# TensorE's instruction order in a batched cross-attention and a mixture of experts: transposes between single projection matmuls, and projections dealt out four or eight a head

## The chip, the cores and the metric

One core of one Trainium2 chip. The metric is the device time of one execution in microseconds (us), the median of several runs of the same kernel on the same chip. Lower is better.

## The reference

The layer takes 32 batches of 112 tokens with 512 channels and a context of 375 rows for each batch. It is a cross-attention with 16 heads of 32 channels and then a feed-forward block with eight experts, of which each token takes two. The query and the output projection quantize their input per token to 8 bit integers; key and value projections are plain fp32.

```
q = w8a8(layernorm(x), wq, bq);  k = ctx @ wk.T + bk;  v = ctx @ wv.T + bv
o = softmax(q @ k.T / sqrt(32) + mask) @ v            # 16 heads of 32
x = x + w8a8(o, wo, bo)                               # quantized per token
h = layernorm(x); top 2 of softmax(h @ router.T), shares normed to 1
x = x + sum over the two experts: share * (silu(h @ gate.T) * (h @ up.T)) @ down.T
```

The hidden width of an expert is 352.

## The kernel before, in words

The program has four parts in a row: weights are prepared (quantized and transposed), `attention` runs over the 32 batches, `route` sorts the tokens into tiles of 128 slots by expert, and `experts` runs over 63 tiles. The change touches the TensorE program of `attention` and of `experts`.

Precise fp32 products are built from fp32r parts: a value is split into a high and a low part, and high x high, high x low and low x high are summed. So each projection of a context takes three matmuls for each 128 channels.

**Attention.** It is a software pipeline over iterations. In iteration `it` TensorE does the scores, transposes and value products of batch `it`, the key and value projections and the query path of batch `n = it + 1`, the output path of batch `m = it - 1`, and the router's logits of batch `m2 = it - 2`. Each iteration is written as 16 heads, with fixed places for all else:

- Head h transposes the probs of head h - 2 (three matmuls with the identity, L563; at heads 0 and 1 those of the last heads of the batch before), then does the score of head h (one matmul, L555), then its share of the projections.
- Projections are 28 steps of three matmuls, 84 in all: seven units (four of K with 376 columns, L590; three of V with 512 columns, L595), each of four steps. Head h takes the steps from 28h/15 to 28(h + 1)/15, so none, three or six matmuls a head; head 15 has none. Two PSUM banks are used in turn, so a unit starts when the one two before it has been read out (`unit_out`).
- The short pieces stand in a row at the end of their head: four transposes of h2_s at head 4, four router products at head 5 (L626), four bf16 transposes of x_int at head 6, four products with wq at head 7 (L637), four transposes of q_tok at head 9, four of out_ts at head 11, four bf16 ones of o_int at head 13 (all L602), four products with wo at head 15 (L655). Value products (L575) stand at the end of heads 2, 6, 10 and 14.

The other engines follow the same 16 heads with orders of their own. VectorE (DVE) reads the score of head h, adds the mask and takes the extreme (L465), then does what else stands at that head: y at head 0 (L470), the second layer norm at heads 2 and 3 (L474 to L481, h_s), k_lo at heads 3, 5, 7, 9 (L490), x_int_t at head 6, q_tok at head 8 (L498), q_lo at 10 (L502), o_tok and its maximum at 11 (L526, L530), the quantization of o at 12 (L444 to L450) and of x at 14, and the read-out of V at 11, 13, 15 (L509). ScalarE (ACT) copies the transposed probs out (L386), splits K (L409), takes Exp (L393) and at head 9 q_hi, at 10 c_hi, at 12 w_hi. GpSimd (POOL) adds the bias to q_tok (L358), and has the pieces of the layer norms and the low parts of context and weights. SP issues the DMAs that stack K and Q into tiles of 96 rows for the scores.

The waits which the change moves or meets are: `softmaxed` before the transposes of probs; `q_biased` before the transposes of q_tok; `ln2` before those of h2_s; `o_steps` before those of o_int; `q_out`, `out_t_out`, `r_out` before a reuse of the bank `misc`.

**Experts.** For tile t TensorE does half of the gate and up matmuls of tile t (12 of 352 columns, L1068), three transposes of the activations `a` of tile t - 1 (L1086), four transposes of the gathered rows of tile t + 1 (L1092), the other 12 gate and up matmuls, and nine matmuls of 512 columns with the down weights for tile t - 1 (L1101).

Of the kernel before, what the change touches and what calls it, by code (L numbers as in the profile page):

```python
# [12 lines left out]
H = 16  # L13
# [147 lines left out]
def attention(nc, W, x, ctx_t, mask, x1, h2):  # L161
# [17 lines left out]
    KDMAS, QDMAS = 12, 12  # L179

    with ExitStack() as ctx:
# [365 lines left out]
        def _(pe):  # L547
# [10 lines left out]
            def turn_probs(b, h):  # L558
                k = b * H + h
                need(pe, softmaxed, k + 1)  # L560
                need(pe, turned_out, k - 1)
                for l in range(LT):
                    mm = pe.transpose(turn[h % 2][0:LC, l * N:(l + 1) * N], probs[:, h % DS, l * LC:(l + 1) * LC],  # L563
                                      W["ident"][0:N, 0:N])
                mm.then_inc(turned, 1)
# [14 lines left out]
            def project(n, q, u, t):  # L580

                if u == 0 and t == 0:
                    need(pe, c_lo_made, n + 1)
                    need(pe, c_hi_made, n + 1)
                if t == 0:
                    need(pe, unit_out, UNITS * n + u - 1)
                bank = proj[(q + u) % 2]
                if u < KT:
                    for w, c in (("wk_hi", c_hi), ("wk_hi", c_lo), ("wk_lo", c_hi)):
                        mm = pe.matmul(bank[:, 0:LP], W[w][:, t, 128 * u:128 * u + 128], c[:, q, t, :],  # L590
                                       start=(t == 0 and w == "wk_hi" and c is c_hi), stop=(t == KT - 1 and w == "wk_lo"))
                else:
                    l = u - KT
                    for w, c in (("wv_hi", c_hi), ("wv_lo", c_hi), ("wv_hi", c_lo)):
                        mm = pe.matmul(bank[0:LC, :], c[:, q, t, l * LC:(l + 1) * LC], W[w][:, t, :],  # L595
                                       start=(t == 0 and w == "wv_hi" and c is c_hi), stop=(t == KT - 1 and c is c_lo))
                if t == KT - 1:
                    mm.then_inc(unit_made, 1)

            def turn_to_misc(src, ident, dst, rows, cols):  # L600
                for t in range(KT):
                    mm = pe.transpose(dst[0:cols, t * rows:(t + 1) * rows], src(t), ident)  # L602
                return mm

            def body(it, par, inside=False):
                has_m2, has_m, has_a, has_n, has_nn, _ = stages(it, inside)
                n, m, m2, nn = it + 1, it - 1, it - 2, it + 2
                p, q = par % 2, (par + 1) % 2
                for h in range(H):
                    if h < 2 and has_m:  # L610
                        turn_probs(m, H - 2 + h)
                    if h >= 2 and has_a:
                        turn_probs(it, h - 2)
                    if has_a:
                        scores(it, par, h)
# [3 lines left out]
                    if h == 4 and has_m2:  # L619
                        need(pe, ln2, 3 * m2 + 3)  # L620
                        need(pe, o_out, 3 * m2 + 3)
                        turn_to_misc(lambda t: h2_s[:, 128 * t:128 * t + 128], W["ident"][0:N, 0:N], misc, N, 128).then_inc(r_made, 1)
                    if h == 5 and has_m2:
                        need(pe, r_out, 2 * m2 + 1)
                        for t in range(KT):
                            mm = pe.matmul(misc[0:N, 0:8], h2_t[:, t, :], W["router"][:, t, :], start=(t == 0), stop=(t == KT - 1))  # L626
                        mm.then_inc(r_made, 1)
                    if h == 6 and has_n:
                        need(pe, ln1, 8 * n + 8)
                        need(pe, q_out, 3 * n)  # L630
                        if has_m2:
                            need(pe, r_out, 2 * m2 + 2)
                        turn_to_misc(lambda t: x_int[:, 128 * t:128 * t + 128], W["ident16"][0:N, 0:N], misc16, N, 128).then_inc(q_made, 1)
                    if h == 7 and has_n:
# [4 lines left out]
                    if h == 9 and has_n:  # L639
                        need(pe, q_biased, n + 1)  # L640
                        turn_to_misc(lambda t: q_tok[:, 128 * t:128 * t + 128], W["ident"][0:N, 0:N], misc, N, 128).then_inc(q_made, 1)
                    if h == 11 and has_m:
                        need(pe, out_t_out, m + 1)
                        if has_n:
                            need(pe, q_out, 3 * n + 3)
                        if has_m2:
                            need(pe, r_out, 2 * m2 + 2)
                        turn_to_misc(lambda t: out_ts[:, t, :], W["ident"][:, :], misc, 128, N).then_inc(o_made, 1)
                    if h == 13 and has_m:
                        need(pe, o_steps, 6 * m + 6)  # L650
                        turn_to_misc(lambda t: o_int[:, 128 * t:128 * t + 128], W["ident16"][0:N, 0:N], misc16, N, 128).then_inc(o_made, 1)
                    if h == 15 and has_m:
                        need(pe, o_out, 3 * m + 2)
                        for t in range(KT):
                            mm = pe.matmul(misc[0:N, :], o_int_t[:, t, :], W["wo_int"][:, t, :], start=(t == 0), stop=(t == KT - 1))  # L655
                        mm.then_inc(o_made, 1)
# [247 lines left out]
def experts(nc, W, R, h2, weights_by_token, out):  # L904
# [10 lines left out]
    FK = [min(128, F - 128 * k) for k in range(FT)]  # L915
    with ExitStack() as ctx:
# [33 lines left out]
        def exists(t, inside):  # L950
            return inside or 0 <= t < NT
# [95 lines left out]
        def _(pe):  # L1047
# [16 lines left out]
            def gate_and_up(t, par, place, steps):  # L1064
                for k in steps:
                    for h, w in ((h_hi, "gate_up_hi"), (h_hi, "gate_up_lo"), (h_lo, "gate_up_hi")):
                        for i, ps in enumerate((gate_ps[par], up_ps[par])):
                            mm = pe.matmul(ps[:, 0:F], h[:, par, 128 * k:128 * k + 128],  # L1068
                                           R[w][:, bass.ds(place * (KT * F2) + (k * F2 + i * F), F)],
                                           start=(k == 0 and h is h_hi and w == "gate_up_hi"), stop=(k == KT - 1 and h is h_lo))  # L1070
                return mm

            def body(t, half, par, inside=False):
                other = 1 - par
                expert, place1 = experts_of(t, par, inside)
                if exists(t, inside):
                    place = expert % 2
                    pe.wait_ge(R["weights_ready"], expert + 1)
                    need(pe, h_lo_made, t + 1)
                    need(pe, act_made, t - 1)  # L1080
                    gate_and_up(t, par, place, range(KT // 2))
                if exists(t - 1, inside):
                    need(pe, act_made, t)
                    need(pe, a_lo_made, t - 1)
                    for k in range(FT):
                        mm = pe.transpose(a_ps[:, 128 * k:128 * k + 128], a[:, other, 128 * k:128 * k + 128], W["ident"][:, :])  # L1086
                    mm.then_inc(a_turned, 1)
                if exists(t + 1, inside):
                    need(pe, rows_in[other], 16 * ((par + 1) // 2 + half + 1))
                    need(pe, h_lo_made, t + 1)  # L1090
                    for k in range(KT):
                        mm = pe.transpose(h_ps[:, 128 * k:128 * k + 128], rows[:, other, 128 * k:128 * k + 128], W["ident"][:, :])  # L1092
                    mm.then_inc(h_turned, 1)
                if exists(t, inside):
                    gate_and_up(t, par, place, range(KT // 2, KT)).then_inc(gated, 1)
# [83 lines left out]
```

## Time and profile before

| | us |
|---|---|
| median of three runs | 1616.57 (1613.74 to 1618.61) |
| profiled execution, its own time | 1616.73 |
| its span, first to last instruction | 1615.0 |
| TensorE busy (PE) | 1501.2 |
| TensorE weight loads busy (PEld) | 1310.1 |
| VectorE busy (DVE) | 899.4 |
| ScalarE busy (ACT) | 881.5 |
| GpSimd busy (POOL) | 660.9 |

PE rows are matmuls and PEld rows the weight loads that go ahead of them. A PE record is longer than the step from one matmul to the next, since matmuls are pipelined, so steps are read from starts. Where the timeline merges equal instructions into one row (x3), it gives the start of the first and the time until the last has ended. Attention takes the span from about 62 to 1100 us, routing from there to about 1165, experts the rest.

### The profile page before, as it was taken

Reading aid. Unit: us, or ns where it says so; the run is one execution under the profiler, and the core shown is the slowest. Engines: PE = TensorE matmul, PEld = TensorE weight load, DVE = VectorE, ACT = ScalarE, POOL = GpSimd, SP = SyncE. Lnnn points to the kernel's source line nnn. Section 1 sums busy time; section 2 is a strip of 40 time slices with the busy share of each in tenths; the row PEclk is TensorE's granted clock in tenths of the full one; section 3 lists DMA queues with packets and bytes.
Section 4 is the critical chain, followed back from the end, with each engine's and each line's share of the span. In section 5 each row is a group of like instructions: output and inputs, shape, how many; then the busy total and the mean of one; then the engine's idle time right before and its main releaser. Section 6 shows DMA issues by size and latency. Waiting matters only on the chain. (4 is left out here: it accounts for less than half of the span.)

```text
span 1615.0 us, 40110 instructions
## 1 busy us (share of the span) xinstructions
PE 1501.2 (93%) x11594; PEld 1310.1 (81%) x11595; DVE 899.4 (56%) x2365; ACT 881.5 (55%) x2097; POOL 660.9 (41%) x671
## 2 busy tenths in 40 slices
PE   2899999999999999999999999983399999999896
PEld 2778888888888888888888888872299999999895
DVE  6557666766676667666776667654722222222221
ACT  2467667676767676676667667761033333333232
POOL 4233334333343234333333343323555555656453
PEclk9999999999999999999999999996599999999998
DMA  5567777677767776777677767763537766666643
GB/s 175 143 168 194 209 204 193 180 224 207 188 177 222 203 194 179 212 201 205 181 199 208 207 183 189 198 168 129 171 67 186 186 155 144 150 152 127 157 78 48
DMA packets 220125, 281.09 MB, mean 174 GB/s; under 512 B 83569, under 2 KB 164977, under 8 KB 220081
## 3 DMA queue, kind: packets, MB, share of 16 engines
q1 hardware_dynamic: 203952, 247.24, 54.4%
q0 software_dynamic: 16128, 33.30, 11.8%
q8 instruction: 23, 0.38, 0.1%
q14 instruction: 22, 0.17, 0.0%
HBM read 118.31 MB, written 66.17 MB: 114 GB/s over the span
## 5 line engine op out<-in xcount | busy, mean ns | idle before, releaser
L465 DVE CUSTOM_DVE_ANT_0 probs<-score,neg_mask 112x375 f32<-112x375 f32 x512 | 279.9, 547 | 262.2 <-PE score L555 260.7
L393 ACT ACTIVATE probs<-probs,neg_max 112x375 f32<-112x375 f32 x512 | 312.2, 610 | 185.8 <-DVE neg_max L465 183.3
L386 ACT ACTIVATE probs_t<-turn 125x336 f32<-125x336 f32 x512 | 225.0, 440 | 110.1 <-PE turn L563 110.1
L563 PE MATMUL turn<-ident,probs 112*125 112x112 f32 x1536 | 265.0, 281 | 2.9 <-ACT probs L393 2.9
L563 PEld LDWEIGHTS turn<-ident,probs 112*125 112x125 f32 x1536 | 222.7, 188 | 38.0 <-issue 14.1
L555 PE MATMUL score<-k_stack,q_stack 96*112 96x376 f32 x512 | 208.4, 407 | 5.9 <-DMA q_stack<-q_lo 5.5
L590 PE MATMUL proj<-ctx_hi,wk_hi 128*128 128x376 f32 x512 | 175.6, 343 | 1.9 <-PEq L29 1.1
L590 PE MATMUL proj<-ctx_hi,wk_lo 128*128 128x376 f32 x512 | 171.9, 336 | 0.0
L590 PE MATMUL proj<-ctx_lo,wk_hi 128*128 128x376 f32 x512 | 171.9, 336 | 0.0
L1031 DVE TENSOR_TENSOR a_lo<-a_ps,a_hi 128x384 fp32r<-128x384 f32 x63 | 35.1, 558 | 244.4 <-ACT a_hi L1006 244.4
L595 PE MATMUL proj<-wv_lo,ctx_hi 128*125 128x512 f32 x384 | 151.7, 395 | 0.0
L595 PE MATMUL proj<-wv_hi,ctx_hi 128*125 128x512 f32 x384 | 151.5, 395 | 0.0
L595 PE MATMUL proj<-wv_hi,ctx_lo 128*125 128x512 f32 x384 | 151.4, 394 | 0.0
L355 POOL TENSOR_SCALAR neg_mask<-neg_mask 112x375 f32<-112x375 f32 x32 | 16.8, 525 | 292.1 <-DMA neg_mask<-mask 292.1
L371 POOL TENSOR_TENSOR ctx_lo<-ctx_stage,ctx_hi 128x1504 fp32r<-128x1504 f32 x31 | 106.5, 3436 | 58.7 <-ACT ctx_hi L430 58.7
L989 POOL DMA_INDIRECT out<-y_rows,scatter_idx x63 | 101.9, 1618 | 57.5 <-POOL scatter_idx L985 51.6
L376 POOL TENSOR_TENSOR w_lo<-w_raw,w_hi 128x1056 fp32r<-128x1056 f32 x32 | 79.0, 2469 | 71.8 <-ACT w_hi L435 71.8
L590 PEld LDWEIGHTS proj<-ctx_hi,wk_hi 128*128 128x128 f32 x512 | 97.4, 190 | 8.3 <-issue 1.5
L1019 ACT ACTIVATE y_rows<-y_ps,row_share 128x512 f32<-128x512 f32 x63 | 43.5, 691 | 106.7 <-PE y_ps L1101 83.5
L575 PE MATMUL out_t<-probs_t,v 125*32 125x112 f32 x3072 | 100.7, 264 | 0.5 <-ACT probs_t L386 0.5
L590 PEld LDWEIGHTS proj<-ctx_lo,wk_hi 128*128 128x128 f32 x512 | 97.6, 191 | 0.0
L575 PEld LDWEIGHTS out_t<-probs_t,v 125*32 125x32 f32 x3072 | 69.6, 110 | 34.3 <-issue 29.9
(198 smaller groups left out, 3419.9 us busy)
## 6 DMA issues: line engine op xcount, KB each, us to landing
k_stack<-k_hi SPq DMA_DIRECT2D x512, 94.0 KB, 2.2
k_stack<-k_lo SPq DMA_DIRECT2D x256, 94.0 KB, 2.3
ctx_stage<-ctx_t SPq DMA_DIRECT2D x32, 750.0 KB, 5.3
q_stack<-q_hi SPq DMA_DIRECT2D x256, 56.0 KB, 2.0
w_raw<-gate_up_t SPq DMA_DIRECT2D x32, 352.0 KB, 3.1
gate_up_dram_hi<-w_hi SPq DMA_DIRECT2D x32, 352.0 KB, 5.5
gate_up_dram_lo<-w_lo SPq DMA_DIRECT2D x32, 352.0 KB, 5.9
gate_up_hi<-gate_up_dram_hi SPq DMA_DIRECT2D x16, 704.0 KB, 4.9
```

Source lines behind the costliest of these rows:

```text
L371: pool.tensor_tensor(c_lo[:, par % 2, :, :], stage[:, :, :], c_hi[:, par % 2, :, :].bitcast(F32), ALU.subtract).then_inc(c_lo_made, 1)
L376: pool.tensor_tensor(w_lo[:, :], w_raw[:, :], w_hi[:, :].bitcast(F32), ALU.subtract).then_inc(w_lo_made, 1)
L386: act.activation(probs_t[:, h % RING_T, :, :], turn[h % 2][0:LC, 0:LT * N].rearrange("p (l n) -> p l n", l=LT), ACT.Copy).then_inc(turned_ ...
L393: act.activation(probs[:, h % DS, :], probs[:, h % DS, :], ACT.Exp, bias=neg_max[:, par % 2, h:h + 1], scale=-1.0, accum_out=total[:, par ...
L465: dve.tensor_tensor_reduce(probs[:, h % DS, :], score[h % 2][0:N, 0:L], neg_mask[:, p, :], 1.0, BIG, ALU.add, ALU.min, neg_max[:, p, h:h + ...
L555: pe.matmul(score[h % 2][0:N, 0:LP], q_st[:, par % 2, h, :], k_st[:, h, :], start=True, stop=True).then_inc(scored, 1)
L563: mm = pe.transpose(turn[h % 2][0:LC, l * N:(l + 1) * N], probs[:, h % DS, l * LC:(l + 1) * LC], W["ident"][0:N, 0:N])
L575: mm = pe.matmul(out_t[QUARTER * i:QUARTER * i + QUARTER, g * N:(g + 1) * N], v[:, par % 2, l, QUARTER * h:QUARTER * h + QUARTER], probs_t ...
L590: mm = pe.matmul(bank[:, 0:LP], W[w][:, t, 128 * u:128 * u + 128], c[:, q, t, :], start=(t == 0 and w == "wk_hi" and c is c_hi), stop=(t = ...
L595: mm = pe.matmul(bank[0:LC, :], c[:, q, t, l * LC:(l + 1) * LC], W[w][:, t, :], start=(t == 0 and w == "wv_hi" and c is c_hi), stop=(t == ...
L989: pool.indirect_dma_start(out, bass.IndirectOffsetOnAxis(ap=si[par][:, 0:1], axis=0), y[:, par, :], None, compute_op=ALU.add).then_inc(sca ...
L1019: act.activation(y[:, other, :], y_ps[other][:, 0:C], ACT.Copy, scale=share[:, other:other + 1]).then_inc(y_made, 1)
```

## The change

In attention, the transposes of a row (and the router's products) no longer stand side by side; each stands alone with one projection matmul behind it, also the three transposes of probs at the start of each head. For that the projections are counted in single matmuls: a table `FIRST` gives each head four or eight of the 84, eight where four short operations stand, and each call names which of the head's matmuls it issues. At head 9 and in others the first transpose stands after the score and one projection matmul; at head 6 and 11 directly after the score; at head 13 after two. Products with wo go between the transposes at head 15. In experts, 6 gate and up matmuls go first instead of 12, then each transpose is followed by one, then the last 11.

The computation is the same. The diff, cut to its core:

```diff
+    FIRST = [0, 4, 8, 12, 16, 24, 32, 40, 44, 48, 56, 60, 68, 72, 80, 84, 84]
+    assert FIRST[H] == 3 * KT * UNITS
...
-            def project(n, q, u, t):
+            def project(n, q, h, i, j=None):
+                for step in range(FIRST[h] + i, FIRST[h + 1] if j is None else FIRST[h] + j):
+                    u, t, part = step // (3 * KT), step // 3 % KT, step % 3
+                    first, final = t == 0 and part == 0, t == KT - 1 and part == 2
...
                 for h in range(H):
-                    if h < 2 and has_m:
-                        turn_probs(m, H - 2 + h)
-                    if h >= 2 and has_a:
-                        turn_probs(it, h - 2)
+                    for l in range(LT):
+                        if h < 2 and has_m:
+                            turn_probs(m, H - 2 + h, l)
+                        if h >= 2 and has_a:
+                            turn_probs(it, h - 2, l)
+                        if has_n and h < H - 1:
+                            project(n, q, h, l, l + 1)
+                        if h == H - 1 and has_m:
+                            if l == 0:
+                                need(pe, o_out, 3 * m + 2)
+                            pe.matmul(misc[0:N, :], o_int_t[:, l, :], W["wo_int"][:, l, :], start=(l == 0), stop=False)
                     if has_a:
                         scores(it, par, h)
-                    if h < H - 1 and has_n:
-                        for step in range(KT * UNITS * h // (H - 1), KT * UNITS * (h + 1) // (H - 1)):
-                            project(n, q, step // KT, step % KT)
...
+                    elif h == 9 and has_n:
+                        project(n, q, h, 3, 4)
+                        for t in range(KT):
+                            if t == 0:
+                                need(pe, q_biased, n + 1)
+                            mm = turn_to_misc(q_tok, W["ident"][0:N, 0:N], misc, t, N, 128)
+                            if t == KT - 1:
+                                mm.then_inc(q_made, 1)
+                            project(n, q, h, 4 + t, 5 + t)
...
+                    elif h == 13:
+                        if has_n:
+                            project(n, q, h, 3, 5)
+                        for t in range(KT):
+                            if has_m:
+                                if t == 0:
+                                    need(pe, o_steps, 6 * m + 6)
+                                mm = turn_to_misc(o_int, W["ident16"][0:N, 0:N], misc16, t, N, 128)
+                                if t == KT - 1:
+                                    mm.then_inc(o_made, 1)
+                            if has_n and t < KT - 1:
+                                project(n, q, h, 5 + t, 6 + t)
...
+                    elif has_n:
+                        project(n, q, h, 3)
...
+    AHEAD = 6
...
-                    gate_and_up(t, par, place, range(KT // 2))
+                    gate_and_up(t, par, place, 0, AHEAD)
...
+                for k in range(FT):
...
                         mm = pe.transpose(a_ps[:, 128 * k:128 * k + 128], a[:, other, 128 * k:128 * k + 128], W["ident"][:, :])
...
+                    if exists(t, inside):
+                        gate_and_up(t, par, place, AHEAD + k, AHEAD + k + 1)
```

Heads 4, 5, 6 and 11 are built like head 9, the transposes of the rows in experts like those of `a`.

## Rows read from the trace of the kernel before

**Rows 1.** Busy time: PE, PEld, DVE, ACT, POOL; granted clock; DMA share and GB/s

```profile
62.00:1060.00 998.00, 993.85 (x8498) 847.67 (x8498) 674.59 (x1901) 698.19 (x1741) 351.45 (x299) 1.00 0.72 196
1200.00:1480.00 280.00, 280.00 (x1669) 262.37 (x1668) 79.14 (x166) 91.62 (x167) 165.30 (x210) 1.00 0.68 156
```

**Rows 2.** Timeline (start us, length us), DVE, head 0 of two iterations

```profile
584.99 0.75 DVE L470 SCALAR_TENSOR_TENSOR y<-misc,o_scale,wo_row 112x512 f32<-112x512 f32 x1
...
617.66 0.75 DVE L470 SCALAR_TENSOR_TENSOR y<-misc,o_scale,wo_row 112x512 f32<-112x512 f32 x1
```

**Rows 3.** Timeline, weight loads, heads 8 and 9 of one iteration

```profile
599.26 0.19 PEld L590 LDWEIGHTS proj<-ctx_hi,wk_hi 128*128 128x128 f32 x1
...
600.12 0.19 PEld L590 LDWEIGHTS proj<-ctx_hi,wk_lo 128*128 128x128 f32 x1
600.30 0.47 PEld L563 LDWEIGHTS turn<-ident,probs 112*125 112x125 f32 x3
...
600.78 0.19 PEld L595 LDWEIGHTS proj<-wv_hi,ctx_hi 128*125 128x125 f32 x1
600.96 0.19 PEld L595 LDWEIGHTS proj<-wv_lo,ctx_hi 128*125 128x125 f32 x1
601.19 0.18 PEld L595 LDWEIGHTS proj<-wv_hi,ctx_lo 128*125 128x125 f32 x1
...
602.45 0.39 PEld L602 LDWEIGHTS misc<-ident,q_tok 112*128 112x128 f32 x4 [0.37 <-POOL q_tok L358]
602.80 0.41 PEld L563 LDWEIGHTS turn<-ident,probs 112*125 112x125 f32 x3
```

**Rows 4.** Timeline, weight loads of other blocks of short operations

```profile
591.46 0.50 PEld L602 LDWEIGHTS misc<-ident,h_s 112*128 112x128 f32 x4
591.92 0.41 PEld L563 LDWEIGHTS turn<-ident,probs 112*125 112x125 f32 x3
...
611.38 0.18 PEld L595 LDWEIGHTS proj<-wv_hi,ctx_lo 128*125 128x125 f32 x1
611.84 0.21 PEld L602 LDWEIGHTS misc<-ident,o_int 112*128 112x128 bf16 x4 [0.28 <-issue]
612.00 0.41 PEld L563 LDWEIGHTS turn<-ident,probs 112*125 112x125 f32 x3
...
1303.13 0.41 PEld L1086 LDWEIGHTS a_ps<-ident,a 128*128 128x128 f32 x3
...
1303.94 0.19 PEld L1068 LDWEIGHTS gate_ps<-gate_up_hi,h_hi 128*128 128x128 f32 x1
1304.06 0.19 PEld L1068 LDWEIGHTS up_ps<-gate_up_hi,h_hi 128*128 128x128 f32 x1
```

**Rows 5.** Timeline, DVE and POOL after score 8

```profile
600.28 0.75 DVE L498 SCALAR_TENSOR_TENSOR q_tok<-misc,x_scale,wq_row 112x512 f32<-112x512 f32 x1
...
601.11 1.29 POOL L358 TENSOR_TENSOR q_tok<-q_tok,bq_row 112x512 f32<-112x512 f32 x1 [2.25 <-DVE q_tok L498]
```

**Rows 6.** Timeline, weight loads after score 15

```profile
582.55 0.74 PEld L655 LDWEIGHTS misc<-wo_int,o_int_t 128*112 128x112 bf16 x4
...
584.45 0.46 PEld L563 LDWEIGHTS turn<-ident,probs 112*125 112x125 f32 x3
```

**Rows 7.** Timeline, DVE, heads 11 and 12

```profile
608.22 0.69 DVE L526 TENSOR_TENSOR o_tok<-misc,inv_total 112x512 f32<-112x512 f32 x1 [0.34 <-PE misc L602]
...
610.92 0.43 DVE L450 TENSOR_SCALAR o_int<-shifted 112x512 bf16<-112x512 f32 x1
```

**Rows 8.** Timeline, first load behind score 3, and DVE

```profile
588.87 0.19 PEld L590 LDWEIGHTS proj<-ctx_hi,wk_hi 128*128 128x128 f32 x1
...
589.90 0.54 DVE L481 TENSOR_SCALAR h_s<-x_s,mv,rstd 112x512 f32<-112x512 f32 x1
```

**Rows 9.** Waits of the weight loads, 200 to 1080 us: total, times, longest

```profile
PEld misc L602 <- POOL q_tok L358: 10.3, 27, 0.4
...
PEld turn L563 <- ACT probs L393: 8.4, 42, 0.8
```

More of the change, by code:

```diff
@@ L556, in scores, with turn_probs @@
                           start=True, stop=True).then_inc(scored, 1)
-            def turn_probs(b, h):
+            def turn_probs(b, h, l):
                 k = b * H + h
[L560 to L565, printed above, removed]
+                if l == 0:
+                    need(pe, softmaxed, k + 1)
+                    need(pe, turned_out, k - 1)
+                mm = pe.transpose(turn[h % 2][0:LC, l * N:(l + 1) * N], probs[:, h % DS, l * LC:(l + 1) * LC],
+                                  W["ident"][0:N, 0:N])
+                if l == LT - 1:
+                    mm.then_inc(turned, 1)
             def values(b, par, g):
@@ L578, in values @@
                 mm.then_inc(valued, 1)
-            def project(n, q, u, t):
[L582 to L603, printed above, removed]
+            def project(n, q, h, i, j=None):
+                for step in range(FIRST[h] + i, FIRST[h + 1] if j is None else FIRST[h] + j):
+                    u, t, part = step // (3 * KT), step // 3 % KT, step % 3
+                    first, final = t == 0 and part == 0, t == KT - 1 and part == 2
+                    if u == 0 and first:
+                        need(pe, c_lo_made, n + 1)
+                        need(pe, c_hi_made, n + 1)
+                    if first:
+                        need(pe, unit_out, UNITS * n + u - 1)
+                    bank = proj[(q + u) % 2]
+                    if u < KT:
+                        w, c = (("wk_hi", c_hi), ("wk_hi", c_lo), ("wk_lo", c_hi))[part]
+                        mm = pe.matmul(bank[:, 0:LP], W[w][:, t, 128 * u:128 * u + 128], c[:, q, t, :], start=first, stop=final)
+                    else:
+                        l = u - KT
+                        w, c = (("wv_hi", c_hi), ("wv_lo", c_hi), ("wv_hi", c_lo))[part]
+                        mm = pe.matmul(bank[0:LC, :], c[:, q, t, l * LC:(l + 1) * LC], W[w][:, t, :], start=first, stop=final)
+                    if final:
+                        mm.then_inc(unit_made, 1)
@@ L605, in body, with turn_to_misc @@
+            def turn_to_misc(src, ident, dst, t, rows, cols):
+                return pe.transpose(dst[0:cols, t * rows:(t + 1) * rows], src[:, 128 * t:128 * t + 128], ident)
             def body(it, par, inside=False):
@@ L623, in body @@
-                    if h == 5 and has_m2:
-                        need(pe, r_out, 2 * m2 + 1)
-                        for t in range(KT):
[L626 to L633, printed above, removed]
@@ L638, in body @@
                         mm.then_inc(q_made, 1)
[L639 to L643, printed above, removed]
-                        if has_n:
[L645 to L648, printed above, removed]
@@ L1062, in experts_of, with gate_and_up @@
                 return known["second"], known["first"] % 2
[L1064 to L1070, printed above, removed]
+            def gate_and_up(t, par, place, first, final):
+                for step in range(first, final):
+                    k, part, i = step // 6, step // 2 % 3, step % 2
+                    h, w = ((h_hi, "gate_up_hi"), (h_hi, "gate_up_lo"), (h_lo, "gate_up_hi"))[part]
+                    mm = pe.matmul((gate_ps, up_ps)[i][par][:, 0:F], h[:, par, 128 * k:128 * k + 128],
+                                   R[w][:, bass.ds(place * (KT * F2) + (k * F2 + i * F), F)],
+                                   start=(k == 0 and part == 0), stop=(k == KT - 1 and part == 2))
                 return mm
```

95 lines of the change are left out of this document (72 added, 23 removed).

## The prediction

> **What bounds the kernel now.** I read the busy time by stretch first, then TensorE's weight loads in order of time, then the three other engines beside them. Inside the two long stages TensorE is busy more than 99% of the time, at the full clock of 2.4 GHz, while DVE and ACT are at 70% or under [rows 1]. So every pause or longer instruction of TensorE shifts the end, and the other engines matter only where TensorE comes to a wait too early. One iteration (one batch) takes 32.6 us, the same DVE instruction standing at 584.99 and 617.66 [rows 2], and 31 iterations (it = 0 to 30) have both projections and scores. All sums are in us.
>
> **How I time TensorE.** The next weight load begins when the matmul before it has really begun, so the step from one load to the next is the real cost of a matmul. A K projection matmul, P, is 0.173 (599.26 to 600.12 is a score and four of them), a V one 0.233 (600.96 to 601.19), a score S 0.174 (600.78 to 600.96) [rows 3]. A transpose T of probs is not bound by its own stream but by the load behind it: the last P begins at 600.30 and S at 600.78, and 0.48 less P is 0.31 for three T [rows 3]. In the experts one gate matmul (0.16), three transposes of a and four of rows take from 1303.13 to 1304.06, 0.11 each, and the load behind the last of them (gate_ps, 128 columns) takes 0.11, 1303.94 to 1304.06, with nothing else in its way [rows 4]. Nowhere does a load start two matmuls ahead.
>
> **The change, part by part.**
>
> *Transposes alone.* T between two P still lets the load of T hide under the P before it, as now. But the load of the P behind it cannot start before T does, and takes 0.11. So a lone T costs 0.11, as much as now in a row. Three T a head: 0.31 becomes 0.33 over K matmuls (heads 0 to 8) and 0.32 over V (125 columns): 9 x 0.013 + 6 x 0.007 = +0.16. The bf16 transposes lose: four of o_int take 0.16 from their first load to the next block's, 611.84 to 612.00 [rows 4], near 0.05 each, and that first load starts only when the V matmul before it (load 611.38, real start 611.61) has ended, not under it. Alone, each pays a load of 0.11 behind it and about 0.015 ahead: 0.125 for 0.05, some seven times of eight: +0.5 with x_int, whose block has the same pattern. The h_s and q_tok transposes run at 0.095 among themselves (591.46 to 591.92 is P plus three) and get 0.11: 8 x 0.014 = +0.1. The router's four products follow the same rule, with +0.04 as an estimate. Sum +0.8; a few P before a T come out 0.003 shorter, so I take **+0.75** an iteration. Bounds: if a lone T cost what a bf16 one does (0.05), 61 fp32 transposes and router products would give 3.7 back; if each switch cost as much as q_tok's exposed load (602.45 to 602.80 is three steps of 0.095 and 0.06 of load [rows 3]), 3.7 more. I stay at the load row, because it is the same load behind the same kind of instruction.
>
> That is where the Trainium skill speaks for the change. "TensorE: Matmul & The Clock Gate", section on what each phase of a matmul is for, says that the queue pulls weight loads ahead of matmuls in flight, into a background buffer. Were that deeper than one, T plus P would cost the sum of their streams. The trace shows one ahead only, in every pair of [rows 3].
>
> *Experts.* Three T of a and four of rows spread over gate and up matmuls: each 0.109 now, 0.110 after. The a it needs was made in the tile before; with 6 matmuls ahead instead of 12 the slack falls from 4.0 (nine y matmuls, 2.1, and twelve of 0.16) to 3.1, and silu and its product are done by then. 63 tiles: under +0.5 in all.
>
> *Where projections stand.* The number per iteration stays 84. But heads 0 to 3, 7, 8, 10, 12, 14 get four where most had six, and in every head three of them now come before the score. So the distance from one score to an instruction that hangs on it shrinks, and this is where the time goes.
>
> **q_tok.** Score 8 (real start 599.26) -> DVE reads it -> q_tok 600.28 -> POOL adds the bias 601.11 to 602.40 -> load of the transpose 602.45 [rows 3, 5]. That chain is 3.19 long and changes by nothing. TensorE now gets there after S + 6 P + three T + S + 6 V = 0.17 + 1.04 + 0.31 + 0.17 + 1.40 = 3.10, so the wait is 0.16 with the exposed load. After: S + P + three (T + V) + S + one V = 0.174 + 0.173 + 1.023 + 0.174 + 0.233 = 1.78. The transposes start at 3.25: wait 1.48, **+1.32**. Behind it in the queue stand the rest of head 9 and all else, and nothing lies beside it, for the queue is in order.
>
> *Softmax.* Score 15 (the load behind it starts at 582.55) -> DVE -> Exp -> load of its transposes 584.45: 1.90 [rows 6]; they stand two heads on. TensorE now passes S, four wo matmuls and all of head 0, and just meets it. After: only the last wo matmul (0.215) follows S: 0.174 + 0.215 + 0.85 + 0.174 = 1.41 to the last P before, so T starts at 2.0 (1.90 plus its own load 0.105) instead of 1.59: 0.42. For score 0 the same with S + P + 0.85 + S + P, and what the first wait has already given: 0.17. Later neighbours have eight projections or a value block in between: no wait. **+0.6**.
>
> *o_int.* Score 11 to the transposes of o_int. DVE: o_tok starts 608.22, o_int starts 610.92 and lasts 0.43 [rows 7]. o_tok follows the out_ts transposes by 0.3; then o_amax, the read of score 12, four steps. After: score 11 -> out_ts transposes, -> o_tok at 1.83 -> amax to 3.16; but score 12, now later at 2.79, is read at 3.35 and the four steps end 1.8 later, 5.15. TensorE gets there at 0.174 + 4 x 0.341 + 0.233 + 1.023 (score 12) + 0.174 + 0.233 + 1.023 (score 13) + 0.174 + 2 x 0.233 = 4.86: **+0.34**. Now it is ready 0.4 early.
>
> *h_s.* It is queued behind the read of score 3: real start 588.87, h_s 589.90 plus 0.54 [rows 8], so ready at 1.62. After, TensorE gets there at S + P + 0.85 + S + P = 1.54, and the load is exposed: **+0.13**. The wait on the fourth K bank (0.07 now, DVE k_lo) goes: -0.07.
>
> No DMA is issued elsewhere in its queue; SP's stacking of q hangs on q_lo, some 3 us later against score 0, with over 2 us left. ACT's and POOL's queues keep their order; ACT needs under 1.0 a head, so it fits heads of 1.2.
>
> **Sum.** 0.75 + 1.32 + 0.6 + 0.34 + 0.13 - 0.07 = 3.1 an iteration, 31 of them 96, experts 0.5: 1616.7 (the profiled execution; it is the runs' median too, 1616.57) + 96 = **1713 us**.
>
> **The rivals.**
>
> A, faster: the transpose alone gets cheap, 0.05 as in the bf16 rows, since a load two ahead fills it. Place: every T. 61 x 0.06 + 8 x 0.075 = 4.3 less than in the forecast, but the waits widen, since the chains keep their length (q_tok 1.66, softmax 0.80, o_int 0.88, h_s 0.5 = 3.8 against 2.5): 3.0 of the 3.1 come back and attention is as now, and the experts gain 7 x 63 x 0.06 = 26: 1590. It decides from a lone T under 0.06. Against it: [rows 4], where a load behind a T takes 0.11 with nothing in its way. 7%.
>
> B, the pull-ahead is two deep, but the fp32 transposes have a stream of their own of 0.095 (the h_s step). Then 53 x 0.015 + 8 x 0.075 = 1.4 less, of which 0.2 goes into waits: 31 x 1.9 = 58: 1675. 7%. The rule of the Trainium skill above would make this of it.
>
> C, only the q_tok wait stands, the other chains being shorter than I lay them: 0.75 + 1.32 = 2.07, 64: 1681. 10%.
>
> D, each switch between transpose and projection costs 0.03 more, half of q_tok's exposed load: +1.9 an iteration: 1770. 6%.
>
> E, no change: a T near 0.065, or waits that some slack in ACT and POOL takes back. 4%. That TensorE's order isn't changed is excluded, since it is written out instruction by instruction.
>
> **How the numbers follow.** Forecast 66%, its own range 1695 to 1735 (the four waits by 20%, a T by 0.005). 1660 to 1745 takes in B and C and leaves out A, D, E and a little of the forecast's own upper side. About 0.3% (5 us) is what a measurement can tell from no change. Faster A and part of E: 0.08; same 0.04; slower 0.88.
>
> **What the profile after would show.** Right: the q_tok transposes' load idle about 1.5 us an iteration on POOL (10.3 in 27 iterations becomes over 40 [rows 9]); waits of the probs transposes on ACT of 15 to 20 where 8.4 are now; o_int near 10; P to T to P stepping 0.17, 0.11, 0.17; the experts' tile unchanged. Wrong: a load that starts before the T ahead of it has begun, a T stepping below 0.1, or a q_tok wait under 1 us: then DVE or POOL does it sooner than laid out. If the clock row falls under 1.00 in attention, the waits cost more than their length.

## The result and the profile after

The changed kernel takes 1716.88 us (median of four runs, 1712.03 to 1718.33) where the kernel before takes 1616.74 on the same chip: a ratio of 1.0616, 95% interval 1.0588 to 1.0644. It is slower by 100 us; 1713 was forecast. The profiled execution took 1712.03, with a span of 1710.3, so the two profiled executions differ by 95.3.

The page of the changed kernel: busy time of the engines, and from the costliest groups the transposes of probs (busy, mean ns of one, idle before them).

```profile
PE 1551.2 (91%) x11594; PEld 1311.4 (77%) x11595; DVE 899.7 (53%) x2365; ACT 886.3 (52%) x2097; POOL 661.2 (39%) x671
...
L567 PE MATMUL turn<-ident,probs 112*125 112x112 f32 x1536 | 416.4, 275 | 9.0 <-ACT probs L397 6.5
L567 PEld LDWEIGHTS turn<-ident,probs 112*125 112x125 f32 x1536 | 287.5, 189 | 52.5 <-issue 28.5
```

No engine other than TensorE has more to do than before: DVE, ACT and POOL are within 5 us. The busy time by stretch, in the columns of [rows 1], says where the time is:

```profile
62.00:1060.00 998.00, 951.82 (x7765) 774.23 (x7763) 617.56 (x1740) 638.60 (x1587) 322.94 (x273) 1.00 0.66 179
1290.00:1570.00 280.00, 280.00 (x1665) 262.14 (x1664) 79.46 (x165) 93.76 (x167) 164.79 (x208) 1.00 0.67 155
```

In the same 998 us of attention TensorE gets 7765 matmuls done, not 8498, and is idle for 46 us where it was idle for 4. In experts it still has no pause, and 1665 matmuls stand against 1669. The granted clock stays 1.00 in both, so nothing here is the clock's. (The row of PE busy, 1501.2 to 1551.2, says little about work: records of pipelined matmuls are longer than their steps.)

One iteration, from y to y on DVE, is 35.93 us long; in [rows 2] it was 32.67. Averaged over iterations 6 to 25 it is 35.95 against 32.62, so +3.34.

```profile
594.18 0.74 DVE L474 SCALAR_TENSOR_TENSOR y<-misc,o_scale,wo_row 112x512 f32<-112x512 f32 x1
...
630.11 0.75 DVE L474 SCALAR_TENSOR_TENSOR y<-misc,o_scale,wo_row 112x512 f32<-112x512 f32 x1
```

What the weight loads of the changed kernel waited for, 200 to 1080 us (total, times, longest), to be held against [rows 9]:

```profile
PEld misc L607 <- POOL q_tok L362: 38.7, 24, 1.6
PEld turn L567 <- issue: 23.1, 110, 0.5
...
PEld misc L607 <- DVE o_int L454: 14.8, 24, 0.6
PEld turn L567 <- ACT probs L397: 10.6, 36, 0.5
PEld misc L607 <- DVE h_s L485: 9.1, 25, 0.4
```

The wait for q_tok is nearly four times as large as before, those for o_int and h_s are new. They are seen one by one in the timeline (start, length). First the weight loads. At 599.96 stands h_s; from 603.61 lone transposes of probs among K projections; at 604.92 the first of x_int (bf16); from 610.12 heads 8 and 9 with q_tok, the stretch of [rows 3]; at 623.30 the first of o_int (bf16); from 1405.52 the transposes of a in experts.

```profile
599.41 0.19 PEld L598 LDWEIGHTS proj<-ctx_lo,wk_hi 128*128 128x128 f32 x1
599.96 0.14 PEld L607 LDWEIGHTS misc<-ident,h_s 112*128 112x128 f32 x1 [0.36 <-DVE h_s L485]
...
603.61 0.19 PEld L598 LDWEIGHTS proj<-ctx_lo,wk_hi 128*128 128x128 f32 x1
603.72 0.19 PEld L567 LDWEIGHTS turn<-ident,probs 112*125 112x125 f32 x1
603.90 0.19 PEld L598 LDWEIGHTS proj<-ctx_hi,wk_lo 128*128 128x128 f32 x1
604.01 0.19 PEld L567 LDWEIGHTS turn<-ident,probs 112*125 112x125 f32 x1
...
604.57 0.18 PEld L559 LDWEIGHTS score<-k_stack,q_stack 96*112 96x112 f32 x1
604.92 0.10 PEld L607 LDWEIGHTS misc<-ident,x_int 112*128 112x128 bf16 x1 [0.17 <-issue]
...
610.12 0.19 PEld L598 LDWEIGHTS proj<-ctx_hi,wk_lo 128*128 128x128 f32 x1
610.30 0.19 PEld L567 LDWEIGHTS turn<-ident,probs 112*125 112x125 f32 x1
...
611.26 0.18 PEld L559 LDWEIGHTS score<-k_stack,q_stack 96*112 96x112 f32 x1
611.50 0.19 PEld L602 LDWEIGHTS proj<-wv_hi,ctx_hi 128*125 128x125 f32 x1
613.30 0.14 PEld L607 LDWEIGHTS misc<-ident,q_tok 112*128 112x128 f32 x1 [1.61 <-POOL q_tok L362]
...
623.30 0.10 PEld L607 LDWEIGHTS misc<-ident,o_int 112*128 112x128 bf16 x1 [0.62 <-DVE o_int L454]
...
1405.52 0.14 PEld L1143 LDWEIGHTS a_ps<-ident,a 128*128 128x128 f32 x1
1405.68 0.19 PEld L1124 LDWEIGHTS gate_ps<-gate_up_hi,h_hi 128*128 128x128 f32 x1
1405.81 0.14 PEld L1143 LDWEIGHTS a_ps<-ident,a 128*128 128x128 f32 x1
```

Then what the waits for q_tok and h_s hang on, in the timelines of POOL and DVE:

```profile
598.68 0.56 POOL L354 TENSOR_TENSOR rstd<-var_eps,minus_half 112x1 f32<-112x1 f32 x1
...
611.98 1.27 POOL L362 TENSOR_TENSOR q_tok<-q_tok,bq_row 112x512 f32<-112x512 f32 x1 [4.91 <-DVE q_tok L502]
```

```profile
598.77 0.55 DVE L469 CUSTOM_DVE_ANT_0 probs<-score,neg_mask 112x375 f32<-112x375 f32 x1 [0.56 <-PE score L559]
599.24 0.08 DVE L469 DVE_READ_ACCUMULATOR2_ANT neg_max<- 112x1 f32 x1
599.36 0.55 DVE L485 TENSOR_SCALAR h_s<-x_s,mv,rstd 112x512 f32<-112x512 f32 x1
...
611.15 0.75 DVE L502 SCALAR_TENSOR_TENSOR q_tok<-misc,x_scale,wq_row 112x512 f32<-112x512 f32 x1
```

Score 8 really begins at 610.12 (the load behind it), and the q_tok transposes load at 613.30, 3.18 later. The loads of P, T, P start at 603.61, 603.72 and 603.90: the load of T starts 0.11 after that of the P ahead of it, which is the step of the T before them, and the P then takes 0.18. So the load of a P behind a T hides under nothing but that T, and a T costs 0.11.

Lengths from one score's real start (the start of the load behind it) to the next, averaged over iterations 6 to 25, beside what the prediction's terms make of the same heads:

| from score | without a wait | term | laid out | measured |
|---|---|---|---|---|
| 0 | 1.20 | softmax 0.42 | 1.62 | 1.640 |
| 1 | 1.20 | softmax 0.17 | 1.37 | 1.360 |
| 3 | 1.20 | none | 1.196 | 1.197 |
| 4 | 2.33 | h_s 0.13 | 2.46 | 2.618 |
| 9 | 2.79 | q_tok 1.48 | 4.27 | 4.263 |
| 13 | 2.84 | o_int 0.34 | 3.18 | 3.189 |

### The profile page after: what moved, and what is told of

It reads as the page before. It is cut to its first block and busy times, and to the rows that moved or that the text cites. A ratio compares the mean times of both kernels' runs of the same rounds, so it can differ in the third digit from the quotient of the medians.

```text
span 1710.3 us, 40110 instructions
## 1 busy us (share of the span) xinstructions
PE 1551.2 (91%) x11594; PEld 1311.4 (77%) x11595; DVE 899.7 (53%) x2365; ACT 886.3 (52%) x2097; POOL 661.2 (39%) x671
## 5 line engine op out<-in xcount | busy, mean ns | idle before, releaser
L567 PE MATMUL turn<-ident,probs 112*125 112x112 f32 x1536 | 416.4, 275 | 9.0 <-ACT probs L397 6.5
L567 PEld LDWEIGHTS turn<-ident,probs 112*125 112x125 f32 x1536 | 287.5, 189 | 52.5 <-issue 28.5
L598 PE MATMUL proj<-ctx_lo,wk_hi 128*128 128x376 f32 x512 | 210.8, 412 | 0.0
L598 PE MATMUL proj<-ctx_hi,wk_lo 128*128 128x376 f32 x512 | 207.8, 406 | 0.0
L598 PE MATMUL proj<-ctx_hi,wk_hi 128*128 128x376 f32 x512 | 202.3, 395 | 1.9 <-PEq L29 1.1
L559 PE MATMUL score<-k_stack,q_stack 96*112 96x376 f32 x512 | 180.2, 352 | 3.5 <-DMA q_stack<-q_lo 3.2
L602 PE MATMUL proj<-wv_hi,ctx_hi 128*125 128x512 f32 x384 | 176.7, 460 | 0.0
L602 PE MATMUL proj<-wv_lo,ctx_hi 128*125 128x512 f32 x384 | 176.2, 459 | 0.0
L349 POOL TENSOR_TENSOR x_s<-y,x_res 112x512 f32<-112x512 f32 x32 | 41.2, 1287 | 153.6 <-DVE y L474 153.6
L598 PEld LDWEIGHTS proj<-ctx_hi,wk_lo 128*128 128x128 f32 x512 | 100.2, 196 | 0.4
```

Source lines behind the costliest of these rows:

```text
L559: pe.matmul(score[h % 2][0:N, 0:LP], q_st[:, par % 2, h, :], k_st[:, h, :], start=True, stop=True).then_inc(scored, 1)
```

## Experiments

Eleven kernels, all of them computing the reference's full output. Ratios are against the kernel before on the same chip; the experiments ran on several chips, so versions are compared with each other by these ratios or by iterations. "An iteration" is the mean length of iterations 6 to 25.

**1. The new table alone.** Everything stands in rows as before; projections are dealt out by the table and stand behind the score.

```diff
-                        for step in range(KT * UNITS * h // (H - 1), KT * UNITS * (h + 1) // (H - 1)):
-                            project(n, q, step // KT, step % KT)
+                        project(n, q, h, 0)     # FIRST[h] to FIRST[h + 1]
```

> The kernel before with the new table alone: projections dealt four or eight a head, but three transposes of probs in a row ahead of the score, all projections behind it, and the other short pieces in rows at the end of their heads. Theory (the time comes from lone transposes, at 0.11 us as the load behind them, and from chains that TensorE meets too early because three projections went ahead of each score): here q_tok's transposes are reached S + 4P + 3T + S + 8V = 3.21 us after score 8, against 3.25 needed, o_int's and h_s's with room; so an iteration is 32.4 to 32.6 us and the kernel 1610 to 1620 us, as before. Rival (the uneven dealing itself starves the short heads, since ACT and DVE need more than a head of four projections): half or more of the 100 us stays, 1660 or more.

Measured 1614.29 (0.9988, 0.9972 to 1.0003), an iteration 32.52, 0.10 less. The table costs nothing. Giving heads with more short operations more projections even shortens the q_tok wait a little:

```profile
PEld turn L564 <- ACT probs L394: 8.4, 42, 0.9
PEld misc L604 <- POOL q_tok L359: 7.0, 27, 0.3
```

**2. The transposes of probs alone between projections,** all other pieces still in rows behind the head's projections.

```diff
                     for l in range(LT):
-                        (three transposes, then the score, then all projections)
+                        turn_probs(b, h - 2, l); project(n, q, h, l, l + 1)
                     scores(it, par, h)
                     project(n, q, h, 3)
```

> The new table, and the three transposes of probs of each head alone between three projections with the score behind them, as in the changed kernel; all other short pieces stay in rows at the end of their heads. Theory: +0.16 us an iteration for longer loads behind the transposes, q_tok reached 2.71 us after score 8 (wait 0.54), the softmax waits of heads 1 and 2 as in the changed kernel (0.42 + 0.17), none for o_int and h_s: +1.1 us an iteration, 1650 us (1640 to 1660). Rival (the lone transposes next to fp32r matmuls cost of their own, the chains do not): 45 of 69 singled instructions are here, so two thirds of the 100 us, 1680.

Measured 1651.15 (1.0207, 1.0187 to 1.0227), an iteration 33.77: +1.25 over experiment 1, and most of it is in two rows:

```profile
PEld turn L564 <- ACT probs L394: 21.0, 52, 0.7
PEld misc L605 <- POOL q_tok L359: 20.0, 26, 0.8
```

Of the 21.0, 16.5 stand behind score 1 (26 times 0.64), where the kernel of experiment 1 has 0.16; the other 4.5 are 0.17 each behind value products, which is no wait for the softmax (see the part on why the prediction was right). With three projections ahead of each score instead of behind it, both chains, which start at a score, have less TensorE work beside them.

**3. The changed kernel with the q_tok transposes in a row behind all eight projections of head 9.**

```diff
-                        project(n, q, h, 3, 4)
+                        project(n, q, h, 3)
                         for t in range(KT):
                             ... transpose t of q_tok ...
-                            project(n, q, h, 4 + t, 5 + t)
```

> The changed kernel, but at head 9 the four transposes of q_tok stand in a row behind all five remaining projections instead of alone behind one. Theory: TensorE reaches them 0.93 us later against score 8, so the wait of 1.47 us falls to 0.54, and the four loads behind save 0.05: -0.98 us an iteration, 31 iterations, 1686 us (1680 to 1692), POOL's wait in the profile at about 0.5 us each. Rival (that idle time is covered elsewhere, since TensorE would wait for another chain next): under 10 us.

Measured 1688.45 (1.0442, 1.0423 to 1.0461), an iteration 35.01, 0.94 less than the changed kernel, and the length from score 9 goes from 4.263 to 3.309. The waits of its weight loads: q_tok is halved, o_int stays.

```profile
PEld misc L607 <- POOL q_tok L362: 19.2, 25, 0.8
...
PEld misc L607 <- DVE o_int L454: 15.4, 25, 0.6
```

**4. The changed kernel with every score ahead of its head's interleave.** The transposes stay alone.

```diff
                 for h in range(H):
+                    if has_a:
+                        scores(it, par, h)
                     for l in range(LT):
                         ...
-                    if has_a:
-                        scores(it, par, h)
```

> The changed kernel with the score of each head moved ahead of its three transposes and projections; the same instructions, all singled as in the changed kernel. Theory: the work stays at +0.75 us an iteration; distance from score 8 to q_tok 2.63 us (wait 0.62), from scores 15 and 0 to their transposes over 2.5 us where 2.0 are needed (no wait), h_s and o_int no wait: 33.7 us an iteration, +1.1, so 1651 us (1643 to 1662). Rival (the cost is in the lone transposes): no change from 1717.

Measured 1653.11 (1.0234, 1.0214 to 1.0254), an iteration 33.83: 2.13 of the 3.34 come back by moving one instruction a head. The waits for the softmax and for h_s are gone from the list, and that for q_tok is nearly halved. The one for o_int is gone too, though a row is left: o_int was ready 0.23 before the load, and 0.28 is what a bf16 load stands idle behind a V matmul in any case (0.28 in [rows 4]):

```profile
PEld misc L607 <- POOL q_tok L362: 21.7, 26, 0.8
...
PEld misc L607 <- DVE o_int L454: 7.3, 26, 0.3
```

**5. Both moves at once** (the edits of 3 and 4).

> The changed kernel with both moves at once: every score ahead of its head's interleave, and the q_tok transposes in a row behind all eight projections of head 9. Then most waits that the change made are gone, and what is left over the kernel before is the price of standing alone (forecast 0.75 an iteration) plus a small o_int wait. By the lengths of heads: head 9 falls from 3.42 to about 2.79 and loses four lone transposes' surplus, so 33.83 - 0.69 = 33.1 an iteration and 1632 us (1627 to 1638); the row for the q_tok wait falls under 0.3 each. Rival, the loss is in waits alone and a lone transpose costs nothing more than one in a row: 1617 or less. Second rival, the waits only move to the next late thing (o_int, the scores waiting for a free bank): 1643 or more.

Measured 1631.27 (1.0115, 1.0082 to 1.0147), an iteration 33.16. The q_tok wait is no longer among its rows, and TensorE is busy for 995.5 of 998 us; the only row on DVE, ACT or POOL is the bf16 load of o_int, as in experiment 4.

```profile
PEld misc L607 <- DVE o_int L454: 7.3, 26, 0.3
```

```profile
62.00:1060.00 998.00, 995.50 (x8394) 844.83 (x8393) 671.25 (x1883) 672.63 (x1717) 348.78 (x296) 1.00 0.71 194
```

So 2.79 of the 3.34 come back, nearly all of it waits, and 0.54 are left with transposes alone. The kernel before also had 0.16 of q_tok wait and 0.07 for a K bank which are not here, so work grew by 0.54 + 0.23 = 0.77 (the second summand is taken from the rows of before, not measured by itself). The four transposes of q_tok stand in a row here; alone, as in the change, they would add 4 x 0.014 by the prediction's term, some 0.83 in all.

**6. The first q_tok transpose directly behind score 9,** that is one projection earlier than in the changed kernel, the last projection of the head behind all.

```diff
-                        project(n, q, h, 3, 4)
                         for t in range(KT):
                             ... transpose t of q_tok ...
-                            project(n, q, h, 4 + t, 5 + t)
+                            project(n, q, h, 3 + t, 4 + t)
+                        project(n, q, h, 7)
```

> The changed kernel with the first transpose of q_tok at head 9 directly behind the score, one projection matmul sooner (that projection goes to the end of the head). Theory: the chain from score 8 ends when it did, so TensorE's wait grows by exactly the 0.233 us of the projection taken out from ahead of it: 31 x 0.235 = 7.3 us more, 1724 (1720 to 1728), and POOL's wait at 1.7 us. Rival (the wait is not set by that chain): 1717 as before.

Measured 1724.61 (1.068, 1.0648 to 1.0712), an iteration 36.20: +0.24 for one V projection (0.235) that no longer stands beside the chain. The wait takes the place of the work moved away, one for one.

```profile
PEld misc L607 <- POOL q_tok L362: 44.7, 24, 1.9
```

**7. The new order in experts alone,** attention as before.

```diff
-                    gate_and_up(t, par, place, range(KT // 2))
+                    gate_and_up(t, par, place, 0, AHEAD)          # and the rest of experts as in the change
```

> Attention as before, experts as in the changed kernel. Theory: seven transposes a tile each get the load of a gate or up matmul behind them, 0.110 to 0.112 us in place of 0.109; the changed kernel's trace has the tile at 6.747 us for 6.727, so 63 tiles make +0.5 to +1.3 us: 1617 to 1618, inside the noise. Rival (lone transposes are cheap, rival A of the prediction): 26 us less.

Measured 1617.16 (twelve runs) against 1617.55: 0.9999, 0.9984 to 1.0014. Seven lone transposes in each of 63 tiles change nothing, so none of them is cheap, and rival A is out.

**8. The kernel before with 128 columns loaded by each transpose of probs, not 125.** The three more are the next columns of probs (or zeros behind the last), and what they give lands in rows of PSUM that nobody reads.

```diff
-            probs = sb("probs", [N, DS, L])
+            probs = sb("probs", [N, DS, L + 3])
...
-            mm = pe.transpose(turn[h % 2][0:LC, ...], probs[:, h % DS, l * LC:(l + 1) * LC], ...)
+            mm = pe.transpose(turn[h % 2][:, ...], probs[:, h % DS, l * LC:l * LC + 128], ...)
```

> The kernel before with one edit: the transposes of probs load 128 columns (three of the next chunk, or three zero columns at the end, whose results are not read) in place of 125, and DVE, ACT write 375 of 378 columns. Theory: what bounds a transpose in a row is the next load; loads of 128 columns for fp32 transposes stand in the trace at 0.14 us in length against 0.19 for 125 columns and step at 0.095. So two of three transposes a head fall from 0.108 to 0.095, the third keeps score's load behind it: 16 x 2 x 0.013 = 0.4 us an iteration, 32 iterations, 13 us less, 1603 (1598 to 1607). Rival (a load's time is its columns at a fixed rate, and 0.095 is h_s's own): 0 to 3 us more.

Measured 1600.02 (0.9884, 0.9867 to 0.9901), the fastest version of the study but for ties, an iteration 32.09 where it was 32.62. A transpose in a row steps at 0.095 instead of 0.109, as expected; the rest, which the expectation had left out, is the first load behind value products, which takes 0.059 instead of 0.106, four times an iteration. The group of these loads on its page stands beside 189 ns in the changed kernel's:

```profile
L567 PEld LDWEIGHTS turn<-ident,probs 112*128 112x128 f32 x1536 | 177.5, 143 | 45.8 <-ACT probs L393 14.9
```

**9. The changed kernel with the same 128 columns** (edits as in 8).

> The changed kernel with the same padding of the probs transposes to 128 columns. Theory: a lone transpose is bound by the projection's load behind it (0.110), and its own load lies under the projection ahead, so its faster load gives nothing: 1717 as the changed kernel, at most 3 us less where a transpose follows a value block or a wait. Rival (the transpose's own load or stream is what bounds it): 45 x 0.013 x 31 = 18 us less, 1699.

Measured 1708.61 (1.0559, 1.0543 to 1.0576), an iteration 35.77. The expectation missed: 0.18 an iteration came back, 5.7 us over 31 (the ratios, 1.0559 and 1.0616, are 9 us apart), not 3 at most. What it had right is the lone transpose over K, still 0.29 with its projection (607.20 to 607.49, the kernel of 9):

```profile
607.03 0.14 PEld L571 LDWEIGHTS turn<-ident,probs 112*128 112x128 f32 x1
607.20 0.19 PEld L602 LDWEIGHTS proj<-ctx_hi,wk_lo 128*128 128x128 f32 x1
607.34 0.14 PEld L571 LDWEIGHTS turn<-ident,probs 112*128 112x128 f32 x1
607.49 0.19 PEld L602 LDWEIGHTS proj<-ctx_hi,wk_hi 128*128 128x128 f32 x1
```

What it left out are the places where the transpose's load stands open (no matmul runs over it), behind value products and behind the longer wait for ACT: the lengths from scores 0, 2, 6, 10 and 14 are each 0.04 shorter. So is that from score 13; others are longer, the one from score 4 by 0.03, and the sum is the 0.18.

**10. The table and the 128 columns together,** in rows (edits of 1 and 8).

> The kernel before with the new table of projections but everything in rows, and the padded transposes. Theory: the two gains are independent: 1614.3 less 13 is 1601 us (1596 to 1606). Rival (with shorter transposes TensorE meets q_tok's or the softmax chain earlier, and the waits take the gain back): 1608 or more.

Measured 1599.6 (0.9886, 0.987 to 0.9901): no gain over 8. The 2.4 us of experiment 1, which were not clear of noise, don't add up: a row has grown in its waits, score 0 of some iterations, and TensorE's rows name what it waits for, the stacking of q by DMA.

```profile
PEld misc L608 <- POOL q_tok L359: 7.8, 27, 0.3
PEld score L560 <- issue: 6.3, 9, 1.8
...
PE score L560 <- DMA q_stack<-q_lo: 2.6, 4, 1.6
```

**11. The kernel of 8 with the q_tok transposes one head later,** behind score 10.

```diff
-                    if h == 9 and has_n:       # behind head 9's projections
+                    if h == 10 and has_n:      # behind score 10, ahead of its projections
```

> The padded kernel (blocks in rows, table as before), with the four transposes of q_tok moved from the end of head 9 to behind the score of head 10. Theory: TensorE reaches them 0.5 us later than now, so the last wait of 0.16 to 0.2 us an iteration goes: 31 x 0.2 = 5 to 6 us less than 1600, 1595. Rival (the stacking of q by SP, 12 transfers behind q_lo, becomes the bound, as some iterations of the two padded kernels show waits of score 0 on it): 1600 or more, with waits of the score on q_stack.

Measured 1600.38 (0.9911, 0.9888 to 0.9934): the rival held. The q_tok wait is gone from the list, steady iterations are 31.85, but three of iterations 6 to 25 take 32.4, and the runs spread from 1595.5 to 1606.3. At the end of each of the three the load of score 0 stands idle for 0.3 to 0.5 us and starts 0.22 to 0.24 after the last transfer into q_stack has landed, where in iterations without a wait 0.4 or more lie between. So it is the stacking of q that comes late, as the rival had it; one of the three on TensorE's row:

```profile
668.90 0.42 PE L559 MATMUL score<-k_stack,q_stack 96*112 96x376 f32 x1 [0.33 <-DMA q_stack<-q_lo]
```

Of two versions with the same time, 8 is the simpler.

## Why the prediction was right

**What bounds the kernel.** Right: TensorE's program is the path, and attention lost 97.2 us between the first and last score (1036.1 to 1133.4) where 31 iterations of 3.1 made 96. (One reading was off without harm: from one Exp to the next with the copy between them ACT takes 1.05, 585.19 to 586.24 in the kernel before, and not under 1.0 a head.) With the two profiled executions 95.3 apart, some 2 came back outside attention; experiments 1 and 7 show no gain that would explain it, and it is within what executions of one kernel differ by.

**Transposes alone, +0.75.** Right in kind, and near in size: experiment 5 leaves this term almost by itself, 0.77, some 0.83 with q_tok's four. T over K is 0.110 and over V 0.108, P stays at 0.174 with a T ahead of it (so rival D is out). The rule of the Trainium skill ("TensorE: Matmul & The Clock Gate", what each phase of a matmul is for), that weight loads are pulled ahead of matmuls in flight, holds here for one load: that of T begins at 603.72, when P has really begun, and that of the next P at 603.90, not before T has. No pair of projections, scores or transposes in the trace shows a second one ahead; rivals A and B hung on that. My "nowhere" was too wide, though: the loads of value products, 32 columns each and four side by side, start 0.08 and more before the matmul ahead of them begins, in both kernels. They stand in blocks, and the change doesn't touch those.

**q_tok, +1.32.** Right to 0.01: 3.18 from score 8 to the load, as in [rows 3, 5], and the length from score 9 is 4.263. The row is 38.7, not over 40, only because 24 of the longer iterations stand in the stretch, 1.61 each. Experiment 3 takes a part of it away, 6 adds to it, 4 and 3 together remove it.

**Softmax, +0.6, and o_int, +0.34.** Right by the lengths from scores 0, 1 and 13. But the profile's row that I named for the first, 15 to 20 on ACT, reads 10.6. Two rows of the same place in two iterations, behind score 0, show why:

```profile
593.81 0.18 PEld L567 LDWEIGHTS turn<-ident,probs 112*125 112x125 f32 x1 [0.52 <-issue]
...
629.67 0.18 PEld L567 LDWEIGHTS turn<-ident,probs 112*125 112x125 f32 x1 [0.46 <-ACT probs L397]
```

Every second time the profile puts the wait down to "issue", 12 times and 6.2 us in all. With these the softmax waits are 16.8, as forecast. And the 8.4 of the kernel before, with which I compared, is mostly no softmax wait: 39 of its 42 are 0.17 each behind value products, where every fp32 load stands idle for as long whatever it waits for.

```profile
588.45 0.40 PEld L563 LDWEIGHTS turn<-ident,probs 112*125 112x125 f32 x3 [0.17 <-ACT probs L393]
```

The row for o_int is 14.8 where I had near 10: 24 times 0.62, of which 0.27 is the idle time that this bf16 load had before too and 0.35 the wait. Rival C, that only q_tok would wait, is out.

**h_s, +0.13: mis-sized, 0.29.** I had h_s queued behind DVE's read of score 3 and nothing else. In the rows above that read ends at 599.32, but h_s starts at 599.36 because POOL's rstd ends at 599.24; where nothing is waited for, DVE starts the next instruction with the accumulator read, here at 599.24. So h_s is 0.12 later than by the read. It hangs on a second chain (y, layer norm on DVE, rstd on POOL) that starts at score 0, not at score 3, and the shorter heads 0 to 3 brought TensorE nearer to it. The other 0.04 of the miss is not traced; the exposed load at that place, which I took at 0.05, is the nearest candidate.

**The rest.** The other heads are 0.01 to 0.02 longer than laid out, which is V's step of 0.235 where I had 0.233; with h_s that makes 3.34 from 3.1. On the other side the first five iterations grew by less (1.0, 0.5, 3.1, 1.6 and 3.0), partly because the kernel before had waits of its own there (1.78 at score 0 of iteration 4) that the changed one hasn't, and the sum over 31 came out at 97. An experts' tile takes 6.747 against 6.727, 1.3 us in all by the trace, where I had under 0.5; experiment 7 can't tell either from nothing.

**Where the time went.** By experiments 1 to 5: dealing the projections out by the table alone -0.1 an iteration; transposes standing alone some +0.8; the rest, over three quarters, is waits, because three projections moved ahead of each score and q_tok's transposes moved ahead of four.

## What to carry to other kernels

A short matmul or transpose between two long ones is not free, even if its own load hides: the load behind it has only the short one to hide under (0.11 us each here). Where a row of transposes already steps at that length, spreading it out gains nothing, and what it does to the distances between a result and its consumers decides. When TensorE's order is written by hand, count for each chain that leaves TensorE and returns how much TensorE work stands between its two ends; what produces for other engines (here the score) goes first, filler after it. And before a row of the wait list is read as a wait, look at its single entries: a fixed idle time can carry an engine's name, and part of a real wait can stand under "issue".

## What the runs showed of the hardware

- The fp32 transposes load 125 columns in 0.188 and 128 in 0.143 (means of 1536), and where the load stands open, behind value products, it costs 0.106 and 0.059 (experiment 8 against before). Loading three columns more was worth 17 us. The Trainium skill, "TensorE: Matmul & The Clock Gate", section on weight-path perf modes, has the fast weight load on for 128 weights of a type other than FP32. For the transposes the trace agrees on the number of columns and not on the type, since these loads are fp32; projection loads of 128 columns take 0.19. Whether the shorter load is that mode, no run here shows.
- In a row, an fp32 transpose with 112 moving columns steps at 0.095 when 128 columns are loaded (h_s) and at 0.109 when 125 are (probs); with 128 moving columns it steps at 0.109 (experts). So in the experts a row is already at the length that a lone transpose has there, whichever of stream and load sets it.
- A bf16 transpose's load doesn't hide under the fp32r matmul ahead of it: it stands idle 0.17 behind a score [the row at 604.92] and 0.28 behind V [rows 4], that is until this matmul is through. It isn't bf16 alone: the first load of a block of value products stands idle 0.24 behind K and 0.36 behind V, and the fp32 load behind such a block 0.17 [the row at 588.45].
